# Product with v in groups of four key tiles, with a new table of steps

### Which function is being tuned?

```python
h = relu(layernorm(x))
q, k, v = (split_heads(h @ W.T + b) for each)          # (8, 8 heads, 1024, 32)
scores = einsum('bhqd,bhkd->bhqk', q, k) * 32 ** -0.5
attn = softmax(where(adj == 0, -inf, scores))
x = x + merge_heads(einsum('bhqk,bhkd->bhqd', attn, v)) @ Wo.T + bo
h = relu(layernorm(x))
mi, mj = h @ Wi.T, h @ Wj.T                            # the messages
x = x + deg[:, None] * (mi + b) + einsum('ij,bjo->bio', adj, mj)
```

### What was edited?

The first four key tiles of a block are multiplied together at step 8k+10, and the last four (two in float32, two in float16) at 8k+14; before, two tiles went at each of 8k+10, +12, +14 and +16. All steps of side pieces and of the turns of the norms are set anew: most pieces now stand at steps that are 0, 1, 4 or 5 modulo 8. The functions are unchanged; they read these tables. An entry of FRONT holds the step of the norm's turn and those of its q, k and v; one of TAIL the steps of o, the turn and two message pieces.

```diff
-FRONT = ((22, 25, 27, 29), (30, 33, 35, 37), (36, 39, 41, 43), (42, 45, 47, 49))
+FRONT = ((19, 21, 24, 25), (26, 28, 29, 32), (32, 33, 36, 37), (38, 40, 41, 44))

-TAIL = ((50, 57, 59, 61), (1, 8, 9, 11), (3, 11, 13, 17), (10, 17, 19, 21))
+TAIL = ((51, 58, 60, 61), (1, 8, 9, 12), (4, 11, 13, 16), (8, 15, 17, 20))

 OWN_SECOND = QB + 1
-TAIL_LAST = {1: TAIL[1], 2: TAIL[2], 3: TAIL[3], 0: (39, 46, 49, 51), OWN_SECOND: (43, 50, 53, 55)}
-SUMS_LAST = 23, 25, 27, 29, 31, 33, 35, 37
+TAIL_LAST = {1: TAIL[1], 2: TAIL[2], 3: TAIL[3], 0: (37, 44, 48, 49), OWN_SECOND: (40, 47, 52, 53)}
+SUMS_LAST = 21, 24, 25, 28, 29, 32, 33, 36

-SUMS = (23, 28, 31, 36, 51, 53, 55, 57)
+SUMS = (27, 35, 45, 48, 49, 52, 53, 56)

-PV = (10, 10, 12, 12, 14, 14, 16, 16)
+PV = (10, 10, 10, 10, 14, 14, 14, 14)
```

### Where does the old version spend its time?

One profiled execution on the slowest core, in us unless ns is written; L12 is line 12 of the kernel. 1 busy time (PEld: TensorE's weight loads), 2 busy tenths in 40 slices (PEclk: granted clock), 3 DMA queues, 4 the chain that ended last, 5 costly groups with the idle time before them and its releaser, 6 DMA issues.

```text
span 1341.8 us, 34033 instructions
## 1 busy us (share of the span) xinstructions
PE 1247.8 (93%) x11846; PEld 856.3 (64%) x11846; DVE 1154.9 (86%) x2700; ACT 1136.5 (85%) x2227; POOL 899.4 (67%) x1337
## 2 busy tenths in 40 slices
PE   3689998999999999999999999899999999899898
PEld 2456755677656775577755776567765777557555
DVE  6599999888898989889898888988899898887884
ACT  5499888988898888988889888898889888898792
POOL 6656667766687666866677766876668666684562
PEclk8799999999999999999999999999999999999999
DMA  8586647566675665668666675676656667842332
GB/s 260 150 178 141 158 116 146 127 145 159 123 150 132 152 145 133 131 134 162 142 131 134 131 163 127 141 127 154 150 128 141 142 147 149 166 96 68 95 68 56
DMA packets 467082, 184.54 MB, mean 138 GB/s; under 512 B 361568, under 2 KB 456160, under 8 KB 466912
## 3 DMA queue, kind: packets, MB, share of 16 engines
q1 hardware_dynamic: 466336, 181.31, 61.3%
q10 hardware_dynamic: 576, 1.05, 0.4%
HBM read 64.82 MB, written 33.55 MB: 73 GB/s over the span
## 4 chain that ended last, share of the span: by engine, by line
PE 61%; issue 10%; ACT 10%; DVE 8%; POOL 6%; DMA 3%; SPq 1%; DVEq 0%; ACTq 0%; POOLq 0%
PE t_ps L780 16%; PE s_ps L769 11%; PE o_ps L802 9%; PE side_ps L955 7%; PE side_ps L858 4%; ACT probs L1023 3%; PE o_ps L808 3%; PE side_ps L917 3%; PE side_ps L889 2%; ACT probs_t L1031 2%; POOL probs L1425 2%; DVE probs L1248 2%; ACT h L1049 2%; DVE probs L1230 1%; PE o_ps L817 1%
## 5 line engine op out<-in xcount | busy, mean ns | idle before, releaser
L1230 DVE CUSTOM_DVE_ANT_0 probs<-s_ps,mask_add 128x1024 f32<-128x1024 f32 x504 | 615.2, 1221 | 126.4 <-PE s_ps L769 121.1
L1023 ACT ACTIVATE probs<-probs,neg_max 128x1024 f32<-128x1024 f32 x504 | 583.1, 1157 | 94.6 <-DVE neg_max L1230 93.3
L1425 POOL TENSOR_TENSOR probs<-probs 128x256 f16<-128x256 f32 x504 | 349.0, 693 | 336.9 <-DVE probs L1248 336.2
L780 PEld LDWEIGHTS t_ps<-ident,probs 128*128 128x128 f32 x3024 | 352.4, 141 | 176.5 <-issue 77.6
L780 PE MATMUL t_ps<-ident,probs 128*128 128x128 f32 x3024 | 425.0, 275 | 41.1 <-ACT probs_t L1031 33.8
L1031 ACT COPY probs_t<-t_ps 128x512 f32<-128x512 f32 x512 | 298.0, 582 | 47.7 <-PE t_ps L780 41.7
L769 PE MATMUL s_ps<-k_op,q_op 128*128 128x512 f16 x1024 | 308.1, 383 | 12.7 <-DMA k_op<-qk_next 9.2
L1239 DVE COPY probs_t<-t_ps 128x256 f32<-128x256 f32 x512 | 211.2, 413 | 2.4 <-PE t_ps L780 2.0
L802 PE MATMUL o_ps<-probs_t,v_op 128*32 128x256 f32 x3072 | 205.1, 385 | 4.3 <-DVE o L1261 4.1
L1248 DVE CAST probs<-probs 128x256 f16<-128x256 f32 x504 | 186.3, 370 | 1.6 <-ACT probs L1023 1.3
L769 PEld LDWEIGHTS s_ps<-k_op,q_op 128*128 128x128 f16 x1024 | 86.8, 98 | 100.7 <-DVE neg_max L1230 44.1
(11 more groups left out here) (106 smaller groups left out, 1405.0 us busy)
## 6 DMA issues: line engine op xcount, KB each, us to landing
x_in<-in_x SPq DMA_DIRECT2D x62, 256.0 KB, 3.0
probs_t<-probs SPq DMA_TRANSPOSE x512, 2.5
qk_other<-qk SPq DMA_DIRECT2D x32, 256.0 KB, 2.5
out<-base SPq DMA_DIRECT2D x32, 256.0 KB, 2.4
v_next<-m SPq DMA_DIRECT2D x24, 256.0 KB, 2.4
v_op<-v_next SPq DMA_DIRECT2D x16, 384.0 KB, 3.7
qk_next<-qk SPq DMA_DIRECT2D x24, 256.0 KB, 2.6
q_op<-qk_next SPq DMA_DIRECT2D x20, 256.0 KB, 3.6
```

Source lines behind the costliest of these rows:

```text
L780: mm = pe.transpose(t_ps[:, half, P * j:P * j + P], probs_of(u)[:, P * k:P * k + P], ident32[:, :])
L1023: nc.scalar.activation(at, at, ACT.Exp, bias=neg_max[:, u:u + 1], scale=-1.0, accum_out=row_sum[:, u:u + 1]).then_inc(r.sems["exp"], 1)
L1230: nc.vector.tensor_tensor_reduce(out=probs_of(u), in0=s_ps[:, u % 2, :], in1=mask_add[:, 2 * qb + qt, :], scale=-1.0, scalar=3e38, op0=ALU ...
L1425: nc.gpsimd.tensor_tensor(probs16[:, u % 4, 1, :], probs_of(u)[:, KT * P:N], probs16[:, u % 4, 0, :], ALU.subtract).then_inc(r.sems["plo"], 1)
```

### What were the times without the change?

| what | value |
|---|---|
| time, median of 3 runs | 1348.33 us (1343.6 to 1349.7) |
| profiled execution, its own time | 1343.61 us |
| its span | 1341.8 us |
| mean granted clock of TensorE | 0.991 |
| TensorE matmul busy | 1247.8 us (93%) |
| VectorE busy | 1154.9 us (86%) |
| ScalarE busy | 1136.5 us (85%) |
| GpSimd busy | 899.4 us (67%) |
| product with v, float32 tiles (L802), passes, busy, mean of one | 3072, 205.1 us, 385 ns |
| chain that ended last | TensorE 61%, issue 10%, ScalarE 10%, VectorE 8%, GpSimd 6% |

### What was predicted before the run?

The prediction took TensorE to bound the kernel where the change acts: 1348 us, less 28 for merges, plus 50 for side-bank waits, gave 1370, shaded to 1367 us; 8 in 10 between 1325 and 1390 us, slower 0.55.

### Faster or slower?

The kernel now needs 7.5% more time.

The changed kernel takes 1447.55 us (1445.74 to 1451.31, four runs) beside 1347.87 us of the kernel before in the same comparison: a ratio of 1.0748, 95% interval 1.0714 to 1.0782. It is 100 us slower, and the time lies far outside the range.

A forecast was written before the change was run, and what follows sets the result against it.

The forecast's parts named there:

- The saving: TensorE's 32-column product with v: each merge gives back 0.22 us (0.09 to 0.36); two per block in 64 blocks, 28 us.
- The waits for the side bank: TensorE's side pieces in consecutive steps wait 0.87 us for ScalarE's read-out of the single bank; about 58 waits, 50 us.
- the first step: Middle rounds: TensorE, busy 154.39 of 160 us, bounds the kernel; savings in its stream shorten a round, new waits lengthen it.
- The shading: Sum lowered from 1370 to 1367 us, since a stall lets ScalarE catch up and absorbs waits already there.
- The strongest way to the other side: ScalarE, relieved in steps without a piece, empties the bank early; few waits, merges pay nearly fully: about 1325 us; faster 0.33.

### Why was the prediction wrong?

The forecast was 1367 us and slower; it came out slower, at 1447.55 us, far beyond the upper bound of 1390 us.

**The saving was sized rightly.** The prediction took 0.22 us for each merge of two groups of the product with v. In the trace of the changed kernel one group of four holds TensorE for 1.87 us where two groups took 2 x 1.00 us and 0.09 us to enter the second time, 2.09 us. At this size 128 merges are worth some 28 us, an estimate.

**The waits for the side bank came as foreseen, and a little more.** Predicted were 58 waits of 0.87 us, 50 us, behind message, q and k pieces. The trace of the changed kernel has exactly 58 of these, 53.5 us. Pieces behind v pieces and neighbour sums, which the prediction left out, wait 20 times more, 15.1 us, and the output product waits 10.9 us for its block. That these waits are lost time was shown by reading the bank out ahead of the exponential: its waits fell from 68.6 to about 6 us and the changed kernel from 1447.55 to 1416.47 us, although the same order makes the kernel before 29 us slower. But a piece in the next step doesn't always wait: with the new table and groups of two, which has as many pieces in consecutive steps, such waits were only some 8 us. The Trainium skill's page "Perfetto Trace Analysis" says under "Matmuls" that independent groups of matmuls should rotate through different PSUM banks, so that one is read out during the next; this trace agrees, with 78 waits in the one side bank where pieces moved into consecutive steps; no run here gave the pieces a second bank.

**What failed is the first step: that TensorE, busy for 154.39 of 160 us, sets the pace, so that only its own stream must be summed.** That share is an average over steps that were balanced. Before, a step on TensorE was scores and transposes, 1.09 us from start to start, and one job more: a product with v (1.00 us and 0.09 us to enter) or a side piece (1.31 us), so 2.18 or 2.40 us. 32 products and 32 pieces fall into the 64 steps of a middle round, and only 4 steps were left with neither. The other engines' parts of each step, from the page of the kernel before, and two maskings of consecutive steps in its timeline:

```profile
L1230 DVE CUSTOM_DVE_ANT_0 probs<-s_ps,mask_add 128x1024 f32<-128x1024 f32 x504 | 615.2, 1221 | 126.4 <-PE s_ps L769 121.1
L1023 ACT ACTIVATE probs<-probs,neg_max 128x1024 f32<-128x1024 f32 x504 | 583.1, 1157 | 94.6 <-DVE neg_max L1230 93.3
...
L1031 ACT COPY probs_t<-t_ps 128x512 f32<-128x512 f32 x512 | 298.0, 582 | 47.7 <-PE t_ps L780 41.7
...
L1239 DVE COPY probs_t<-t_ps 128x256 f32<-128x256 f32 x512 | 211.2, 413 | 2.4 <-PE t_ps L780 2.0
...
L1248 DVE CAST probs<-probs 128x256 f16<-128x256 f32 x504 | 186.3, 370 | 1.6 <-ACT probs L1023 1.3
...
L1023 ACT ACTIVATION_READ_ACCUMULATOR probs<-probs,neg_max 128x1 f32 x504 | 97.5, 194 | 0.0
```

```profile
740.17 1.21 DVE L1230 CUSTOM_DVE_ANT_0 probs<-s_ps,mask_add 128x1024 f32<-128x1024 f32 x1
...
742.06 1.22 DVE L1230 CUSTOM_DVE_ANT_0 probs<-s_ps,mask_add 128x1024 f32<-128x1024 f32 x1
```

VectorE's add up to 2.08 us (masking 1.22, read of the extreme 0.08, copy 0.41, cast 0.37); they overlap a little, so that it takes 1.89 us from one masking to the next where it doesn't wait. ScalarE's add up to 1.93 us (exponential 1.16, its sum 0.19, copy 0.58), and both have norms and read-outs besides. With groups of four there are 16 products and 32 pieces, hence at least 16 steps in which TensorE has only scores and transposes, 1.09 us of work, and VectorE still some 1.9 us (**bare steps**). TensorE can't use the rest to run ahead: the scores have two buffers, and the turned tiles (t_ps) one, which ScalarE copies out behind an exponential and whatever else its step holds. What the merge takes out of one step is gone from TensorE's total, but it can't be carried to another step.

The grouping alone, with all pieces at their old steps, shows it: TensorE's stream alone would give about 1320 us, and the kernel took 1400 us, 54 us more than before. With some 28 us freed by the merges, about 82 us (54 + 28) were lost in 113 more bare steps, 0.72 us each. When 108 bare steps of this kernel were filled with some 94 us of useless matmuls, it took only 15 us more: 0.73 us of room in each. The two estimates agree.

In the table, two tails moved means that two output products, with their norms' turns and messages, stand up to three steps later than in the changed kernel.

| kernel | bare steps | pairs of pieces in consecutive steps | us |
|---|---|---|---|
| before | 53 | 51 | 1347 |
| before, three message pairs made | 74 | 72 | 1358 |
| groups of four alone | 166 | 51 | 1400 |
| the same, 108 bare steps filled with 94 us of matmuls | 58 | 51 | 1415 |
| changed | 152 | 112 | 1447.55 |
| changed, side bank read ahead of the exponential | 152 | 112 | 1416 |
| new table with groups of two (two tails moved) | 136 | 112 | 1439 |
| new table, groups split over two steps | 45 | 112 | 1429 |
| the same, two tails moved | 60 | 112 | 1423 |

**The main cause, then:** the change takes TensorE's work out of a schedule with nearly the same load in every step and makes it uneven. The grouping alone costs 54 us, by bare steps that cost more than the merges save; the new table on top of it costs 47 us (1447.55 after 1400.06 us). Reading the side bank out ahead of the exponential took 31 us off the changed kernel; that the bank's waits are most of the 47 us is inferred. In the trace of the changed kernel TensorE's idle time rose from 94 to 186 us: 68 us of the rise are waits for the side bank, 11 us for the output product and 10 us more of the transposes. But when the bank's waits fell to about 6 us, those of the transposes rose from 48.4 to 77.0 us. So the two parts overlap, and their shares depend on the order: the table alone, with two tails moved, costs 93 us, and the grouping on top of it only 8 us (1447.55 after 1439.46 us). The waits of the transposes are 96.7 us with the grouping alone but 48.4 us in the changed kernel; that the other engines catch up while a piece waits for its bank would explain it, but wasn't tested.

**The shading did not come.** The prediction took 3 us off because a stall would let ScalarE catch up and absorb waits already there. Against the kernel before, those waits grew, from 38.5 to 48.4 us at the transposes. The strongest way to the other side, too, counted the steps without a piece as relief. With the grouping alone, where the side pieces stay as they were, the kernel lost 54 us in such steps on balance.

What stays open: with the groups split over two steps, which leaves few bare steps, the new table still costs 76 to 82 us. Waits for the side bank are 30 to 35 us of it; waits of ScalarE for GpSimd (27 us in one of the two runs) and of the output product (28 us in the other) were seen beside them. Their shares weren't separated. TensorE's mean granted clock was also lower in these two runs, 0.980 and 0.983 beside 0.991 before, which by an estimate (the difference times some 1270 us of busy time) is 14 and 10 us.

The Trainium skill's page "Perfetto Trace Analysis" says under "Optimization Strategy" that the same gap repeating on the engine that should be saturated can mean too little SBUF or PSUM for the next tile. The trace of the grouping alone agrees: 143 waits of the transposes, 96.7 us, for the copies out of the one t_ps; no run here gave it a second buffer.

### What carries over to other kernels?

Where engines pass units through buffers one or two deep, cost a change of order step by step: here a step took about as long as its slowest engine, and time that TensorE saved in one step was of no use in another, with no buffer to hold the lead. Merging jobs to save switches pays only if the steps that they leave have other work; count the steps left with nothing else before counting the switches. When pieces share one PSUM bank, add the time from the end of one piece to the end of its read-out, the exponential ahead of it included, and keep the next piece at least that far away.

### What did the runs show of the hardware?

Behind waits in the middle of busy work TensorE's granted clock fell. In the run with the groups split over two steps, TensorE waited 3.64 us for the output product (736.89); the stretch behind it had a granted clock of 0.60 on average, between the levels 1.2 and 2.4 GHz, and was at 1.00 again behind that (stretch, length, then busy us of TensorE, its weight loads, VectorE, ScalarE, GpSimd, clock, DMA):

```profile
732.00:736.80 4.80, 1.25 (x10) 0.82 (x7) 4.00 (x10) 4.51 (x9) 4.12 (x7) 1.00 0.85 165
736.89:741.20 4.31, 4.31 (x22) 3.22 (x23) 1.81 (x2) 0.36 (x1) 0.58 (x1) 0.60 0.34 87
741.20:746.00 4.80, 4.80 (x46) 2.81 (x48) 4.80 (x15) 4.80 (x11) 3.60 (x7) 1.00 0.43 95
```

The output product took 2.21 us there in place of 1.47, so this wait cost more than its own length. That run has eight such waits of 2.9 to 3.7 us: seven of the products behind them took 2.21 to 2.72 us, and behind the eighth (1077.43), whose product took 1.47 us, the granted clock was 0.65 up to 1082.00.

Shorter waits were followed by it at times. The changed kernel waited seven times 1.46 to 1.58 us for the output product; two of these products took 2.15 and 2.20 us, the other five 1.47 us. The stretch behind the first of the two, in the same columns:

```profile
401.08:405.00 3.92, 3.92 (x20) 2.96 (x21) 2.90 (x6) 2.16 (x5) 2.63 (x4) 0.58 0.75 171
```

This is not the cause of the result: the changed kernel's mean granted clock was 0.988 beside 0.991 before, by an estimate (0.003 of 1257.9 us busy) some 4 of the 100 us.
